# The first normalisation moved from VectorE to ScalarE, with the bm product, the final sum and the scan's carry in other slots

## The diff under test

- `norm_apply` of all chunks from the fourth on moves from VectorE in slot 4 to ScalarE in slot 6, as `x * rs + shift`; GpSimd makes the column `shift = -mean * rs`.
- The tiles of the scan get a ninth column. ScalarE copies the last `r` into it (`carry`, slot 5), and the two VectorE instructions ahead of the scan go.
- Both halves of the bm product stand in slot 6.
- The final sum (`finish`) of a chunk moves from slot 7 to slot 2 of the next body.
- At the start, `ternary(1)` moves out of body 0 to slot 1 of body 1, the scan of the third chunk moves to slot 0 of body 1, the statistics of the fourth chunk to slot 2 of body 1, and ten warming products stand ahead of the first `rest` product instead of six.

```diff
-        TERNARY_AT = {(0, 4): 0, (0, 6): 2, (0, 7): 1, (1, 3): 3, ...}
+        TERNARY_AT = {(0, 4): 0, (0, 6): 2, (1, 1): 1, (1, 3): 3, ...}
...
+            def shift1_of(q):                      # GpSimd
+                nc.gpsimd.tensor_tensor(off1[:, :], mv1[:, :, 0], minus_one[:, :], ALU.mult).then_inc(negated1, 1)
+                pool.wait_ge(negated1, upto(q) - 3)
+                pool.wait_ge(rstd1, upto(q))
+                nc.gpsimd.tensor_tensor(shift1[:, :], off1[:, :], rs1[:, :], ALU.mult).then_inc(shifted1, 1)
...
+            def carry(q):                          # ScalarE
+                act.wait_ge(r_set, upto(q))
+                nc.scalar.copy(cx2[:, :, :, 0], r[:, :, :, T]).then_inc(r_carried, 1)
...
+            def norm_apply(q):                     # ScalarE
+                act.wait_ge(shifted1, upto(q) - 3)
+                act.wait_ge(xh1_t, upto(plus(q, -1)))
+                act.wait_ge(x_norm_in[q[1] % 2], landed(q))
+                for t in range(TILES):
+                    last = nc.scalar.activation(xh1[:, t, :], x_norm[:, q[1] % 2, t, :], ACT.Identity,
+                                                bias=shift1[:, t:t + 1], scale=rs1[:, t:t + 1])
+                last.then_inc(xh1_set, 1)
...
                         if norm:                   # ScalarE, slot 5
+                            carry(project)
                             square(norm)
                     if j == 6:
                         if project:
                             rest_high(project)
                         if attend:
                             normed_high(attend)
+                        if norm:
+                            norm_apply(norm)
...
                 if exists(plus(q, -1)):            # VectorE, scan
-                    for k in range(K):
-                        last = nc.vector.scalar_tensor_tensor(
-                            out=cx2[:, k, :, 0], in0=r[:, k, :, T - 1], scalar=cols[:, C_DECAY + k:C_DECAY + k + 1],
-                            in1=cx2[:, k, :, 0], op0=ALU.mult, op1=ALU.add)
-                    last.then_inc(r_first, 1)
-                    dve.wait_ge(r_first, upto(plus(q, -1)))
+                    dve.wait_ge(r_carried, upto(plus(q, -1)))
...
                     if j == 2:                     # VectorE
                         if project:
                             ret_low(project)
+                        if exists(plus(c, -3)):
+                            finish(plus(c, -3))
                         if attend:
                             residual(attend)
...
                     if j == 4:
                         if project:
                             inp_low(project)
-                        if norm:
-                            norm_apply(norm)
                         if ffn:
                             hidden_low(ffn, 2)
...
-                        if ffn:                    # slot 7
+                        if ffn and peeled == NC - 1:
                             finish(ffn)
...
                         if j == 6:                 # TensorE
                             from_inp(project, 0)
+                            from_inp(project, 1)
                         if j == 7:
-                            from_inp(project, 1)
                             from_rest(project)
```

More of the change, by code:

```diff
@@ L96, in build @@
         cx = sb("cx", [P, 2, K, B, T])
-        cx2 = sb("cx2", [P, K, B, T])
-        keep = sb("keep", [P, K, B, T])
-        r = sb("r", [P, K, B, T])
+        cx2 = sb("cx2", [P, K, B, T + 1])
+        keep = sb("keep", [P, K, B, T + 1])
+        r = sb("r", [P, K, B, T + 1])
         st1, mv1 = sb("st1", [P, TILES, 6]), sb("mv1", [P, TILES, 2])
         ve1, rs1 = sb("ve1", [P, TILES]), sb("rs1", [P, TILES])
+        off1, shift1 = sb("off1", [P, TILES]), sb("shift1", [P, TILES])
+        minus_one = sb("minus_one", [P, TILES])
         xh1 = sb("xh1", [P, TILES, D])
@@ L147, in build @@
         stats1, mean1, vare1, rstd1, xh1_set = (sem(n) for n in ("stats1", "mean1", "vare1", "rstd1", "xh1_set"))
-        squared, r_first, r_set = sem("squared"), sem("r_first"), sem("r_set")
+        squared, r_carried, r_set = sem("squared"), sem("r_carried"), sem("r_set")
         xh1_t = sem("xh1_t")
+        shifted1, negated1 = sem("shifted1"), sem("negated1")
         ret_set, ret_hi_set, ret_lo_set = sem("ret_set"), sem("ret_hi_set"), sem("ret_lo_set")
@@ L218, in build @@
         SIGN_AT = {(0, 3): 0, (0, 5): 2, (0, 7): 1, (1, 0): 3, (1, 2): 4, (1, 4): 5, (1, 6): 6, (1, 7): 7}
-        TERNARY_AT = {(0, 4): 0, (0, 6): 2, (0, 7): 1, (1, 3): 3, (1, 5): 4, (2, 0): 5, (2, 1): 6, (2, 3): 7}
+        TERNARY_AT = {(0, 4): 0, (0, 6): 2, (1, 1): 1, (1, 3): 3, (1, 5): 4, (2, 0): 5, (2, 1): 6, (2, 3): 7}
         CHUNK, NEXT_CHUNK, THIRD = (0, 0), (0, 1), (0, 2)
@@ L303, in _ @@
             nc.gpsimd.memset(minus_half[:, :], -0.5)
+            nc.gpsimd.memset(minus_one[:, :], -1.0)
             nc.gpsimd.memset(eps[:, :], LN_EPS).then_inc(const_set, 1)
+            nc.gpsimd.memset(cx2[:, :, :, 0], 0.0)
             nc.gpsimd.memset(state[:, 1, :, N - B:N], 0.0).then_inc(const_set, 1)
@@ L326, in body @@
                     rstd1_of(norm)
+                    if peeled != 0:
+                        shift1_of(norm)
                 if peeled == NC - 1:
@@ L379, in square @@
                     act.wait_ge(r_set, upto(plus(q, -1)))
-                nc.scalar.activation(cx2[:, :, :, :], cx[:, q[1] % 2, :, :, :], ACT.Square).then_inc(squared, 1)
+                nc.scalar.activation(cx2[:, :, :, 1:T + 1], cx[:, q[1] % 2, :, :, :], ACT.Square).then_inc(squared, 1)
             square((0, 0))
@@ L473, in _ @@
             scaled_high(a_hi, WA, S_A)
+            carry((0, 0))
             square((0, 1))
@@ L517, in first @@
                 rest_high(NEXT_CHUNK)
+                carry(NEXT_CHUNK)
                 square(THIRD)
@@ L616, in retain @@
                                         ret_ps[:, :].rearrange("p (k t b) -> p k t b", k=K, t=T),
-                                        r[:, :, :, :].rearrange("p k b t -> p k t b"), ALU.mult).then_inc(ret_set, 1)
+                                        r[:, :, :, 1:T + 1].rearrange("p k b t -> p k t b"), ALU.mult).then_inc(ret_set, 1)
             def ret_low(q):
@@ L669, in residual @@
                 dve.wait_ge(bo_added[par], landed(q))
+                if exists(plus(q, -2)):
+                    dve.wait_ge(y_set, upto(plus(q, -2)))
                 dve.wait_ge(att_sum, upto(q))
@@ L783, in _ @@
             for k in range(K):
-                last = nc.vector.tensor_scalar(keep[:, k, :, 1:T], keep[:, k, :, 1:T],
+                last = nc.vector.tensor_scalar(keep[:, k, :, 1:T + 1], keep[:, k, :, 1:T + 1],
                                                cols[:, C_DECAY + k:C_DECAY + k + 1], None, ALU.add)
@@ L878, in first @@
                 rest_all(NEXT_CHUNK)
-                ternary(1)
                 rest_low(NEXT_CHUNK)
-                scan(THIRD)
             def body(c):
@@ L889, in body @@
                     if j == 0:
-                        if norm:
+                        if norm and peeled != 1:
                             norm_stats(norm)
@@ L893, in body @@
                             state_low(attend)
-                        if norm:
+                        if norm and peeled != 1:
                             norm_mean(norm)
+                        if peeled == 1:
+                            scan(project)
                     if j == 1:
@@ L903, in body @@
                             ret_low(project)
+                        if exists(plus(c, -3)):
+                            finish(plus(c, -3))
                         if attend:
                             residual(attend)
+                        if peeled == 1:
+                            norm_stats(norm)
+                            norm_mean(norm)
                     if j == 3:
@@ L1124, in keep_warm @@
                     nc.tensor.matmul(hid_ps[1][:, 0:D], idle[:, 0:P], idle[:, :], start=True, stop=True)
-            WARM = {"start": 26, "ret": 20, "top": 8, "bm": 8, "rest": 6}
+            WARM = {"start": 26, "ret": 20, "top": 8, "bm": 8, "rest": 6, "first_rest": 10}
             WARM_STEP = 6
@@ L1172, in first @@
                 from_inp(NEXT_CHUNK, 1)
-                keep_warm(WARM_STEP)
+                keep_warm(WARM["first_rest"])
                 from_rest(NEXT_CHUNK)
```

## The program it belongs to

```python
# per time step, for all 32 sequences
r = decay * r + kt * vt                       # k = v = ctx
retained = (qt * r).reshape(B, D)             # q = layernorm(x)
inp = retained @ Wi.T + bi
gate = jax.nn.sigmoid(inp @ Wg.T + bg)
blended = gate * state + (1.0 - gate) * inp
state = jnp.tanh(blended @ A.T + inp @ Bm.T)
out = state @ Wo.T + bo
...
x = x + jnp.tanh(g_xattn[0]) * recurrence(layernorm(x), ctx, ctx, ...)
x = x + jnp.tanh(g_ffn[0]) * ffn(layernorm(x), ...)   # relu(x @ Wq1.T + b1) @ Wq2.T + b2
```

## Where the time went without the edit

| what | value |
|---|---|
| time, median of 3 | 333.91 us (333.72 to 334.59) |
| profiled execution: its own time | 334.08 us |
| its span | 332.0 us |
| TensorE matmul busy | 310.6 us, 94% |
| VectorE busy | 292.4 us, 88% |
| ScalarE busy | 223.4 us, 67% |
| GpSimd busy | 74.3 us, 22% |
| the product of slot 7's step starts in two bodies of the loop, four bodies apart | 113.31 us and 186.69 us |
| one ScalarE activation of 128x256 (`hid`, `inp`, `gate`) | 0.47 us |
| one TensorE matmul of the bm product: starts apart in its row of six | 0.12 us |

### One profiled run, no edit

How to read it: one execution, slowest core, us unless ns; L and a number is a source line. 1 busy time by engine, 2 the same in 40 slices (tenths; PEclk the granted TensorE clock), 3 DMA queues, 4 the chain that set the end, 5 groups by cost and what they waited for, 6 DMA issues and landing times. The chain is left out here.

```text
span 332.0 us, 10139 instructions
## 1 busy us (share of the span) xinstructions
PE 310.6 (94%) x3817; PEld 280.8 (85%) x3817; DVE 292.4 (88%) x872; ACT 223.4 (67%) x515; POOL 74.3 (22%) x110
## 2 busy tenths in 40 slices
PE   7889797999999999999999999999999999999995
PEld 5678676898989898998989898989989898998784
DVE  4899788999898999989898989989898989897763
ACT  4675446675759586775758586767757585856694
POOL 2021123122131213131131222131311312141230
PEclk9999989999999999999999999999999999999999
DMA  7903413317152443416160534324171515152321
GB/s 255 405 10 95 96 34 60 70 34 160 34 110 82 67 128 47 114 42 147 32 158 32 95 95 63 126 35 123 35 155 32 95 32 95 35 76 54 65 33 63
DMA packets 19399, 29.16 MB, mean 88 GB/s; under 512 B 1840, under 2 KB 10288, under 8 KB 19120
## 3 DMA queue, kind: packets, MB, share of 16 engines
q0 software_dynamic: 8720, 8.39, 17.7%
q1 hardware_dynamic: 10224, 19.93, 17.6%
q10 hardware_dynamic: 432, 0.53, 0.4%
HBM read 16.26 MB, written 4.19 MB: 62 GB/s over the span
## 5 line engine op out<-in xcount | busy, mean ns | idle before, releaser
L440 ACT ACTIVATE state<-pre_ps,sc 128x64 f32<-128x64 f32 x128 | 40.0, 312 | 79.6 <-PE pre_ps L1021 77.7
L430 ACT ACTIVATE hid<-hid_ps,b_s 128x256 f32<-128x256 f32 x120 | 50.2, 470 | 11.2 <-PE hid_ps L1060 9.8
L1072 PE MATMUL y_ps<-w_q,h_lo 128*128 128x256 bf16 x240 | 55.5, 272 | 0.0
L1060 PE MATMUL hid_ps<-xt_hi,w_q 128*128 128x256 f16 x240 | 55.5, 272 | 0.0
L1060 PE MATMUL hid_ps<-xt_lo,w_q 128*128 128x256 f16 x240 | 55.5, 272 | 0.0
L1072 PE MATMUL y_ps<-w_q,h_hi 128*128 128x256 bf16 x240 | 55.5, 272 | 0.0
L1015 PE MATMUL pre_ps<-m_hi,a_hi 128*128 128x32 f16 x508 | 42.6, 178 | 9.2 <-DVE m_hi L654 9.1
L1015 PEld LDWEIGHTS pre_ps<-m_hi,a_hi 128*128 128x128 f16 x508 | 33.9, 96 | 16.7 <-DVE m_hi L654 13.2
L703 DVE TENSOR_TENSOR h_lo<-hid,h_hi 128x512 f16<-128x512 f32 x60 | 41.1, 686 | 3.1 <-ACT h_hi L436 1.4
L1015 PE MATMUL pre_ps<-m_hi,a_lo 128*128 128x32 f16 x508 | 41.5, 176 | 0.0
L436 ACT CAST h_hi<-hid 128x512 f16<-128x512 f32 x60 | 37.1, 619 | 1.9
(11 more groups left out here) (176 smaller groups left out, 916.9 us busy)
## 6 DMA issues: line engine op xcount, KB each, us to landing
x_norm<-x_in SPq DMA_DIRECT2D x16, 256.0 KB, 2.8
cx<-ctx_in SPq DMA_DIRECT2D x16, 256.0 KB, 3.0
x_res<-x_in SPq DMA_DIRECT2D x16, 256.0 KB, 2.7
x_res<-bo_g POOLq DMA_DIRECT2D x16, 256.0 KB, 4.8
x<-b_g POOLq DMA_DIRECT2D x15, 256.0 KB, 3.9
y_out<-y SPq DMA_DIRECT2D x15, 256.0 KB, 2.0
w_raw<-w_in SPq DMA_DIRECT2D x2, 1024.0 KB, 9.1
wsq<-wsq_in SPq DMA_DIRECT2D x3, 256.0 KB, 5.9
```

The costliest lines, as they stand in the source:

```text
L430: last = nc.scalar.activation(hid[:, p % 2, u, :], hid_ps[p % 2][:, u * N:(u + 1) * N], ACT.Relu, bias=b1_s[:, 2 * p + u:2 * p + u + 1], s ...
L440: nc.scalar.activation(state[:, q[1] % 2, :, step_cols(j)], pre_ps[q[1] % 2][:, :].rearrange("p (k n) -> p k n", k=K)[:, :, step_cols(j)], ...
L1060: last = nc.tensor.matmul(hid_ps[p % 2][:, u * N:(u + 1) * N], w1_q[:, k, cut], v[:, par, k, :], start=n == 0, stop=n == len(terms) - 1)
L1072: last = nc.tensor.matmul(y_ps[:, t * D:(t + 1) * D], h[:, f, t * P:(t + 1) * P], w2_q[:, f, :], start=f == 0 and t == 0 and h is h_hi, st ...
```

## A guess before measuring

TensorE was taken as the loop's bound, at 18.35 us a body. Gains of 6.5 us in the loop and about 1 us at the start gave 333.9 - 7.5 = 326.4, said as 326.8 us; range 324.3 to 330.3 us.

## Measured

The edit saved 2.9% of the run time.

The changed kernel takes 324.43 us (median of 4, 324.02 to 325.28) against 334.25 us of the kernel before, run on the same chip (median of 4, 333.72 to 334.76). The ratio is 0.971, with a 95% interval of 0.968 to 0.974: 2.9% faster, 9.8 us.

The account below looks back on a forecast made before the run.

Parts of the forecast that it names:

- The wait ahead of slot 7's step goes: Loop, slot 7: TensorE's 0.66 us gap between the last bm product and the step, shown as 0.50 idle, would be covered.
- Both sides of that gap count: Ahead of slot 7's step: six more bm products fill 0.7 us, and VectorE reaches m_hi about 0.5 us sooner without the carry.
- VectorE's slack from the normalisation: Slot 4: VectorE loses about 0.65 us of normalisation, so it gets over a microsecond of slack per body.
- 0.1 to 0.3 us given back at rest_lo: Slot 7: with less work to cover rest_lo, TensorE would wait 0.1 to 0.3 us there in each body.
- The net of 0.6 us in eleven bodies, 6.5 us: Loop: net gain of 0.6 us a body, in about eleven bodies that have the wait, 6.5 us.
- The final sum "only moves": Slot 2: the final sum only moves, into a slot where TensorE has 2.6 us of work.
- About 1 us at the start: Start: the 2.0 us wait for rest_lo behind ternary(1) goes, less four warming products and later waits: about 1 us.
- The sum: Whole kernel: 333.9 - 7.5 = 326.4 us, given as 326.8 us to allow for some new wait.
- The allowance of 0.4 us for "some new wait": Whole kernel: the forecast time was raised from 326.4 to 326.8 us for some new wait.
- The rival: Slots 5 and 6: added ScalarE work makes m_hi and rest_lo 0.8 us later, ending near 336 us; chance of slower 0.06.

## Review

### Why the prediction was right, and where its terms were off

The time, 324.43 us, lies in the range of 324.3 to 330.3 us, at its lower edge; 326.8 us was said. The gain was 9.8 us where 7.1 were forecast.

**The main cause.** VectorE's carry ahead of the scan held up `m_hi` and `rest_lo` of slot 7 in every body, while TensorE, the bound of the loop, stood idle for 0.66 us. Moved to ScalarE by itself, the carry shortened the kernel from 334.92 to 329.74 us, the body from 18.34 to 17.97 us and the distance from the last bm product to the step from 0.78 to 0.40 us; put back by itself, it took the changed kernel from 324.43 to 330.75 us and the body from 17.77 to 18.13 us. No other part weighs as much in these runs: with the bm product put back alone the kernel took 327.16 us. The normalisation and the final sum were not moved alone.

**The wait ahead of slot 7's step goes.** Right. The step started 0.78 us after the last bm product and now starts 0.12 us after it.

**Both sides of that gap count: bm products in it, VectorE sooner at it.** Right in kind, and unequal in size. Without the bm move the body is 17.93 us, without the carry 18.13 us, against 17.77 us with both and 18.34 us before. The bm products need one thing more: added to the kernel with the carry alone, they leave its body at 17.97 us, as long as the final sum stays in slot 7.

**VectorE's slack from the normalisation.** The forecast counted 0.65 us of relief in slot 4 among the things that help. The relief is there and is worth nothing in a body beside the other parts: with the normalisation back on VectorE the body is 17.77 us, the same, and `m_hi` of slot 7 comes 0.64 us early in both. In the changed kernel `rest` and the scan start 0.03 and 0.04 us after the gate and the square of ScalarE end, so a VectorE that is free sooner can't start them sooner. In the kernel before `rest` started 0.20 us after the gate's end, so alone the move could have brought about 0.2 us there (an estimate, not run). The Trainium skill, in "Perfetto Trace Analysis", section "Optimization Strategy", says to look for the gaps on the engine to be optimised and what blocks it there. This case agrees: the gap ahead of slot 7's step ended with `m_hi` of VectorE, and the work right ahead of `m_hi` there was the part that paid, 0.36 us a body, while relief three slots earlier paid 0.00 us.

**0.1 to 0.3 us given back at rest_lo.** Right: 0.28 us.

**The net of 0.6 us in eleven bodies, 6.5 us.** The number is right: 6.32 us in the eleven bodies from 3 to 13. Its terms don't add up to it: a gap of 0.66 us closed, less 0.1 to 0.3 us given back, is 0.36 to 0.56 us a body. What filled the difference is a wait that the forecast didn't have: the four `m_lo` products of slot 7 started 0.39 us after the step before and 0.21 us after it now, 0.18 us more. That is luck in the sum. The count of bodies missed two: body 2 gained 0.61 us and body 1 0.31 us.

**The final sum "only moves".** This step failed. The forecast saw only that slot 2 has room for it. With the carry and the bm product moved but the final sum left in slot 7, the body stays at 17.97 us, because the sum's 0.66 us on VectorE stand ahead of `m_hi` and `m_lo` of slot 0, and `m_lo` comes 0.11 us late there; the run that differs from that one in the final sum's slot, and in the order of the start, has 17.77 us. The net of 0.6 us needs this move, and the forecast gave it no share. And in the last body it costs: slot 2 there has no product with Wi to cover it, TensorE waits 0.50 us for the `m_hi` of slot 3, and 0.59 us of the gain are lost up to the end:

```profile
295.03 0.19 PE L1047 MATMUL pre_ps<-m_hi,a_hi 128*128 128x32 f16 x1 [0.50 <-DVE m_hi L681]
```

From the `rest` product of body 14 to the end of the span it takes 34.9 to 35.0 us in all three kernels that have the final sum in slot 7, and 35.4 to 35.5 us in all five that have it in slot 2.

**About 1 us at the start.** Right for `ternary(1)`. Put back into body 0 it costs 1.92 us up to body 0, and later waits take back half, so 1.0 us is left at the end; this is read between two kernels at full clock there, of which the other has the normalisation put back. By the trace of the whole change the start gives more, 0.21 us before the first chunk and 1.95 us up to body 0; bodies 1 and 2 add 0.31 and 0.61 us, and the forecast had no term for them.

**The sum.** By the profiled executions 8.8 us: 0.2 before the first chunk, 1.95 in body 0, 0.9 in bodies 1 and 2, 6.3 in eleven bodies, less 0.6 at the end. TensorE's clock fell for some 4 us in both of these executions. At full clock the gain is about 9.2 us: the span is 331.3 to 331.5 us in the three executions with a mean clock of 1.00 among the fourteen of the kernel before that ran beside the experiments, and 322.2 to 322.3 us in three of the four of the changed kernel. The other 0.6 us of the 9.8 go, as far as the record shows, with how often the clock fell: in one of four executions of the changed kernel and in eleven of those fourteen. For the four that the result compares with, the clock isn't on record. So the time lies at the edge of the range in part by luck. The allowance of 0.4 us for "some new wait" went the wrong way.

**The rival happened only in a small part.** ScalarE's added work in slots 5 and 6 was to hold back the square and the scan, or the last tanh, by 0.8 us. The two activations, 0.47 us each in the forecast, take 1.11 us together, and the tanh behind them still waits 0.17 us for TensorE; about 0.2 us more would have started that loss. The square is held back a little: the scan starts 0.73 us after `rest`, and 0.61 us after it in the kernel before with the carry alone, so 0.12 us and not 0.8.

### What to carry to other kernels

In a pipeline where each engine takes its work in program order, price a move by the row that ends the bound engine's wait and by what stands right ahead of that row on its engine; the same microseconds taken off the same engine three slots earlier may be worth nothing. When a wait is covered with other work, look at the next operand that the same engine delivers: here the wait moved from `m_hi` to `rest_lo`, and from slot 7 to slot 0. A piece moved into a slot "with room" has to be checked in the first and last bodies too, where the room is missing.

### What the runs showed of the hardware

An activation of 128x256 with a column for the scale and one for the bias, from SBUF to SBUF, took 0.615 us (mean of 26), where the activations of the same shape from PSUM with a bias column took 0.47 us. The forecast had taken 0.47. No run here separates the second column from the other source.

TensorE's granted clock fell in some executions and not in others of one kernel. The changed kernel's profiled execution shows 0.50 from 50 to 52 us, which is 1.2 GHz, after a stretch (46 to 48 us) in which TensorE was busy 0.69 of 2 us; the span was 0.9 to 1.0 us longer than those of the three executions at full clock. In the kernel with `ternary(1)` put back TensorE was busy 0.19 of 2 us from 37 to 39 us, and the clock stayed at 1.00 in that execution. The Trainium skill, in "TensorE: Matmul & The Clock Gate", section "What's actually happening", names two levels of the gate, 1.2 and 2.4 GHz. This trace agrees as far as it goes: a switch from 1.00 to 0.50 inside the window before would give its 0.68, and no window of 2 us in the trace is below 0.50.

The busy share of TensorE said little here: 94% before and 95% after, for a run 2.9% shorter. The Trainium skill, in "Perfetto Trace Analysis", section "Identifying the Most-Contended Engine", says that matmul busy time is no good measure of the distance to the limit. What showed the gain was the distance between starts.
